# Expert weights in three transfers of 128 inner units each, in a kernel that runs a GRU scan and a mixture of experts side by side

**Trace summary.** The page is one execution under the profiler, slowest core; times in us unless marked ns, Lnnn a source line. Parts: engine busy times, 40 slices in busy tenths (PEclk is TensorE's granted clock), DMA queues, the critical chain, the costliest instruction groups (busy, mean ns, idle before and its releaser), DMA issues.

```text
span 2766.6 us, 153440 instructions
## 1 busy us (share of the span) xinstructions
PE 2143.1 (77%) x67948; PEld 1614.9 (58%) x68239; DVE 1712.8 (62%) x6676; ACT 1107.0 (40%) x3658; POOL 632.3 (23%) x1656
## 2 busy tenths in 40 slices
PE   7798987878888868777775877777777777777675
PEld 3333434357777756666654666666666666666564
DVE  5666657446666667666767866667766667664232
ACT  5456552633333323343432343343333343344343
POOL 3313201011111113211223231122411132322232
PEclk9899999989999999999999999999999999999899
DMA  4000000050011120333432043343333333235575
GB/s 173 33 18 17 18 2 2 3 182 22 31 39 43 40 91 24 125 131 133 137 120 82 5 136 125 121 155 114 116 129 112 135 124 103 99 127 204 202 275 208
DMA packets 92233, 273.44 MB, mean 99 GB/s; under 512 B 11568, under 2 KB 30384, under 8 KB 76464
## 3 DMA queue, kind: packets, MB, share of 16 engines
q1 hardware_dynamic: 82560, 214.98, 22.5%
q0 software_dynamic: 9008, 48.63, 5.2%
HBM read 201.44 MB, written 62.13 MB: 95 GB/s over the span
## 4 chain that ended last, share of the span: by engine, by line
DVE 29%; PE 29%; issue 13%; ACT 5%; DMA 2%; POOL 1%; DVEq 1%; POOLq 0%; ACTq 0%; SPq 0%
PE ps L1546 16%; PE ps L1577 6%; DVE turn L1403 4%; DVE npre L1406 4%; PE ps L1598 4%; DVE turn L1392 4%; DVE turn L1397 3%; ACT parts_h L1300 3%; DVE hst L1413 3%; DVE hst L1416 2%; DVE ur L1395 2%; DVE hnew L1414 2%; PE ps L1615 2%; DVE uz L1399 1%; DVE up L1386 1%
## 5 line engine op out<-in xcount | busy, mean ns | idle before, releaser
L1546 PE MATMUL ps<-whh,hst 128*8 128x128 f16 x49152 | 839.0, 223 | 390.5 <-DVE hst L1416 264.9
L1546 PEld LDWEIGHTS ps<-whh,hst 128*8 128x8 f16 x49152 | 713.5, 89 | 525.0 <-DVE hst L1416 360.4
L1187 POOL COPY hb<-hst 128x32 f16<-128x32 f16 x512 | 173.7, 339 | 1477.0 <-DVE hst L1416 1476.8
L1293 ACT ACTIVATE keep_r<-ur 128x16 f32<-128x16 f32 x512 | 118.3, 231 | 731.5 <-DVE ur L1395 731.5
L1577 PE MATMUL ps<-xT,bulk 128*128 128x128 f16 x5136 | 356.7, 224 | 51.1 <-issue 45.9
L1577 PEld LDWEIGHTS ps<-xT,bulk 128*128 128x128 bf16 x5136 | 316.7, 101 | 99.8 <-issue 53.2
L1392 DVE STREAM_TRANSPOSE turn<-ps 128x128 f32<-128x128 f32 x512 | 162.1, 317 | 181.0 <-PE ps L1546 176.1
L1386 DVE TENSOR_TENSOR up<-ps,sg 128x128 f32<-128x128 f32 x417 | 121.6, 292 | 240.7 <-ACT sg L1284 229.6
L1413 DVE TENSOR_TENSOR_SCAN hst<-keep_z,parts_h 128x32 f16<-128x32 f32 x512 | 115.2, 225 | 166.8 <-ACT parts_h L1300 166.7
L527 DVE TENSOR_REDUCE mx<-ps 128x2 f32<-128x256 f32 (+3 forms) x256 | 196.4, 818 | 33.9 <-PE ps L715 33.5
L432 ACT ACTIVATE stage<-ps,cs 128x1024 f32<-128x1024 f32 (+3 forms) x256 | 186.7, 790 | 73.1 <-PE ps L738 64.6
(11 more groups left out here) (191 smaller groups left out, 2956.6 us busy)
## 6 DMA issues: line engine op xcount, KB each, us to landing
bulk<-in_experts SPq DMA_DIRECT2D x90, 1152.0 KB, 6.1
taken<-rows_in SPq DMA_DIRECT2D x107, 256.0 KB, 4.0
rows_out<-yt SPq DMA_DIRECT2D x107, 256.0 KB, 2.2
rows_in<-taken SPq DMA_DIRECT2D x46, 256.0 KB, 3.4
gi_scratch<-bulk SPq DMA_DIRECT2D x72, 128.0 KB, 1.7
spare<-gi_scratch SPq DMA_DIRECT2D x36, 128.0 KB, 3.2
gi<-gi_scratch SPq DMA_DIRECT2D x36, 128.0 KB, 3.5
x2T<-in_xT SPq DMA_DIRECT2D x4, 1024.0 KB, 7.3
```

The source lines that it names most:

```text
L1546: mm = pe.matmul(ps[j * COLS:j * COLS + 2 * B, bank, 0:P], hst[:, 1 + 2 * B * k:1 + 2 * B * (k + 1)], whh[:, s, k, at:at + P], start=(k + ...
```

**Timings so far.**

| | before |
|---|---|
| median of 3 runs | 2760.56 us (2751.21 to 2767.84) |
| the profiled execution | 2768.56 us, span 2766.6 us |
| granted TensorE clock, mean | 0.957 |
| PE busy | 2143.1 us (77%), 67948 instructions |
| DVE busy | 1712.8 us (62%) |
| ACT busy | 1107.0 us (40%) |
| POOL busy | 632.3 us (23%) |
| 16 DMA engines | 273.44 MB, mean 99 GB/s |
| DMA share from 2650 to 2767 us | 0.68, 240 GB/s |
| expert loads | 90 by SP's queue, 27 by POOL's |

**Task.**

```python
# x (4, 512, 512) f32; attention with a sampled conditioning is added to x first
x = x + attn(cond(x, cond_2048), wq, wk, wv, wo)
# then a GRU over the 512 positions, state (4, 512), and an FFN of experts on its outputs
def cell(h, x):
    gi = x @ W_ih + b_ih
    gh = h @ W_hh + b_hh
    r = sigmoid(i_r + h_r); z = sigmoid(i_z + h_z)
    n = tanh(i_n + r * h_n)
    return (1.0 - z) * n + z * h
def mlp(x, w1, w2, w3):            # D = 512, inner I = 352
    return (silu(x @ w1.T) * (x @ w3.T)) @ w2.T
# E = 16 experts, TOPK = 2 per token by sigmoid(x @ gate.T), weights normalised;
# plus one shared mlp of inner size 704
y = shared_mlp(xf) + sum_e weight[:, e] * mlp(xf, w1[e], w2[e], w3[e])
x = x + y
```

**Change tried.** The inner units of each expert are stored in DRAM as three arrays instead of one, one for each 128 units, each with the rows of `up` and of `down` for its units. A buffer has three parts of 3,072 bytes per partition, each with a semaphore. A part is loaded after the `down` of the same chunk of the piece that had the buffer. The plan begins at most two parts in one step of the scan, one where the load is an indirect one, and three after the scan; the first may begin seven steps before the first group ends, instead of four. TensorE waits for each part before its chunk.

```diff
-UPW = 2 * (D // P) * HC * P
-ROW = UPW + HC * D
+UPW = 2 * (D // P) * P
+PART = UPW + D
+ROW = HC * PART
...
-        self.load = [max(self.end[0] - 4, 0 if m < WS else self.down[self.last_of_load[m - WS]] + 1) for m in range(self.loads)]
-        for m in range(1, self.loads):
-            self.load[m] = max(self.load[m], self.load[m - 1])
+        late = [False] * self.loads
+        for p in self.pieces:
+            late[p[4]] = p[1] is not None and p[2] >= E
+        self.load, at, begun = [], self.end[0] - 7, 0
+        for m in range(self.loads):
+            self.load.append([])
+            for hc in range(HC):
+                free = 0 if m < WS else self.down[self.last_of_load[m - WS] - HC + 1 + hc] + 1
+                if free > at or begun >= (3 if at >= S else 1 if late[m] else 2):
+                    at, begun = max(at + 1, free), 0
+                self.load[m].append(at)
+                begun += 1
...
-        weights = [bulk[:, n * ROW:(n + 1) * ROW].bitcast(BF16) for n in range(WS)]
+        weights = [[bulk[:, (n * HC + c) * PART:(n * HC + c + 1) * PART].bitcast(BF16) for c in range(HC)] for n in range(WS)]
...
-                    sp.wait_ge(down_done, plan.last_of_load[m - WS] + 1)
+                    sp.wait_ge(down_done, plan.last_of_load[m - WS] + 2 - HC + hc)
                 e = E + loads_of[m][3] if x is None else t
-                sp.dma_start(weights[m % WS], a["experts"][e * P:(e + 1) * P]).then_inc(weights_in[m % WS], 16)
+                sp.dma_start(weights[m % WS][hc], a["experts%d" % hc][e * P:(e + 1) * P]).then_inc(weights_in[m % WS][hc], 16)
...
-                pool.wait_ge(down_done, plan.last_of_load[m - WS] + 1)
-                nc.gpsimd.indirect_dma_start(out=weights[m % WS], out_offset=None, in_=a["experts"],
+                pool.wait_ge(down_done, plan.last_of_load[m - WS] + 2 - HC + hc)
+                nc.gpsimd.indirect_dma_start(out=weights[m % WS][hc], out_offset=None, in_=a["experts%d" % hc],
...
-                    if hc == 0:
-                        pe.wait_ge(*arrival(m))
-                        if x is not None:
-                            pe.wait_ge(turned_out, plan.job_of_tile[x] + 1)
-                stationary = weights[m % WS][:, 0:UPW].rearrange("p (w k i) -> p w k i", w=2, k=KT)
+                    pe.wait_ge(*arrival(m, hc))
+                    if hc == 0 and x is not None:
+                        pe.wait_ge(turned_out, plan.job_of_tile[x] + 1)
+                stationary = weights[m % WS][hc][:, 0:UPW].rearrange("p (w k i) -> p w k i", w=2, k=KT)
```

More of the change, by code:

```diff
@@ L989, in scan_and_ffn @@
         taken_in = [sem("taken_in0"), sem("taken_in1")]
-        weights_in = [sem("weights_in%d" % n) for n in range(WS)]
-        owner_in = [sem("owner_in%d" % n) for n in range(WS)]
+        weights_in = [[sem("weights_in%d_%d" % (n, c)) for c in range(HC)] for n in range(WS)]
+        owner_in = [[sem("owner_in%d_%d" % (n, c)) for c in range(HC)] for n in range(WS)]
         up_done, sg_done, up1_done, hidf_done, hid_hi, hid_lo, down_done = (
@@ L1057, in scan_and_ffn @@
         y_at = listed((y, i) for y, i in enumerate(plan.y_out))
-        load_at = listed((m, i) for m, i in enumerate(plan.load))
+        load_at = listed(((m, hc), plan.load[m][hc]) for m in range(plan.loads) for hc in range(HC))
         fetch_at = listed((x, i) for x, i in enumerate(plan.fetch))
@@ L1072, in chosen_late, with arrival @@
             return loads_of[m][1] is not None and loads_of[m][2] >= E
-        def arrival(m):
+        def arrival(m, hc):
             alike = [q for q in range(m % WS, m + 1, WS) if chosen_late(q) == chosen_late(m)]
-            return (owner_in if chosen_late(m) else weights_in)[m % WS], 16 * len(alike)
+            return (owner_in if chosen_late(m) else weights_in)[m % WS][hc], 16 * len(alike)
         block = ctx.enter_context(nc.Block())
@@ L1100, in gi_load, with load_weights @@
                 sp.dma_start(gi[blk % 2][:, m].rearrange("p b t -> p (b t)"), gi_dram[blk, :, m]).then_inc(gi_in[blk % 2], 16)
-            def load_weights(m):
+            def load_weights(m, hc):
                 g, x, t = loads_of[m][0:3]
@@ L1147, in _ @@
                     fetch(x)
-                for m in load_at[i]:
+                for m, hc in load_at[i]:
                     if not chosen_late(m):
-                        load_weights(m)
+                        load_weights(m, hc)
                 if i >= 1:
@@ L1216, in spread_rows, with load_weights @@
                                                  in_=rows[:, r % 2], in_offset=None).then_inc(spread[r % 2], 16)
-            def load_weights(m):
+            def load_weights(m, hc):
                 g, x, t = loads_of[m][0:3]
                 pool.wait_ge(routed, g + 1)
-                pool.wait_ge(down_done, plan.last_of_load[m - WS] + 1)
-                nc.gpsimd.indirect_dma_start(out=weights[m % WS], out_offset=None, in_=a["experts"],
+                pool.wait_ge(down_done, plan.last_of_load[m - WS] + 2 - HC + hc)
+                nc.gpsimd.indirect_dma_start(out=weights[m % WS][hc], out_offset=None, in_=a["experts%d" % hc],
                                              in_offset=bass.IndirectOffsetOnAxis(ap=owners[:, g % 2, t - E:t - E + 1], axis=0)).then_inc(
-                                                 owner_in[m % WS], 16)
+                                                 owner_in[m % WS][hc], 16)
             def gather(g, c):
@@ L1576, in up @@
                         moving = hb[:, g % 2, s, k, c * P:(c + 1) * P] if x is None else xT[:, x % 2, s * KT + k]
-                        mm = pe.matmul(accumulators(n)[:, w * P:(w + 1) * P], stationary[:, w, k, hc * P:(hc + 1) * P], moving,
+                        mm = pe.matmul(accumulators(n)[:, w * P:(w + 1) * P], stationary[:, w, k], moving,
                                        start=(w + k + s == 0), stop=(k == KT - 1 and s == 1), skip_group_check=True)
@@ L1595, in down @@
                 pe.wait_ge(hid_lo, n + 1)
-                at = UPW + hc * D
                 for s in range(2):
-                    mm = pe.matmul(ps[:, YB, :], hid[:, n % HIDS, s], weights[m % WS][:, at:at + D],
+                    mm = pe.matmul(ps[:, YB, :], hid[:, n % HIDS, s], weights[m % WS][hc][:, UPW:UPW + D],
                                    start=(opens and x is not None and s == 0), stop=False, skip_group_check=True)
@@ L1692 @@
            for w, sw in ((L0_ffn_w1, L0_ffn_sw1), (L0_ffn_w3, L0_ffn_sw3))]
-    ups = np.stack(ups, axis=1).transpose(0, 4, 1, 3, 2).reshape(E + PSEUDO, P, UPW)
+    ups = np.stack(ups, axis=1).transpose(0, 4, 1, 3, 2).reshape(E + PSEUDO, P, 2, KT, HC, P)
     downs = padded(np.concatenate([np.asarray(L0_ffn_w2).transpose(0, 2, 1), np.asarray(L0_ffn_sw2).T.reshape(PSEUDO, TOPI, D)]))
-    downs = downs.reshape(E + PSEUDO, HC, P, D).transpose(0, 2, 1, 3).reshape(E + PSEUDO, P, HC * D)
-    experts = np.concatenate([ups, downs], axis=2).reshape((E + PSEUDO) * P, ROW)
+    downs = downs.reshape(E + PSEUDO, HC, P, D)
+    experts = [np.concatenate([ups[:, :, :, :, c].reshape(E + PSEUDO, P, UPW), downs[:, c]], axis=2).reshape((E + PSEUDO) * P, PART)
+               for c in range(HC)]
     r = np.arange(P)
@@ L1713 @@
         "gate": rows(np.asarray(L0_ffn_gate_w).T[unit]),
-        "experts": experts,
+        "experts0": experts[0], "experts1": experts[1], "experts2": experts[2],
         "counters": np.stack([r[:, None] < r[None, :], np.ones((P, P), bool)], axis=1).astype(np.float16),
```

**After the run.** The kernel now needs 3.4% less time.

The changed kernel takes 2666.43 us (median of 4 runs, 2660.72 to 2672.66) against 2759.19 us (median of 4 runs, 2751.21 to 2767.84): a ratio of 0.9664, 95% interval 0.9623 to 0.9705, and 93 us less. The profiled execution has a span of 2659.5 us, 107.1 us less than the one before. The one before was the longest of its four, so differences between the two traces come out some 14 us too large in total.

The account below looks back on a forecast made before the run. The prediction took the kernel from step 128 as bound by the scan, then after 2512 us by the experts alone; 2760.6 - 45 (stalls) - 20 (tail) + 5 (POOL and SP) = about 2700 us, range 2660 to 2745.

Parts of the forecast that it names:

- Stalls in the scan from weight loads, through the fetch of instructions: Before the state matmuls: 111.4 us idle in 83 stalls, read as TensorE's instruction fetch standing behind the burst of a load.
- What the prediction says the engine holds ready: In the scan: a stall is what the instruction fetch is late beyond what TensorE holds ready; no size given for it.
- The burst should last some 4 us instead of 6: In the scan: with at most two thirds of a load begun per step, a burst of weight traffic shortens this much.
- 45 us for the stalls: In the scan: stalls shrink by more than a third, taken as 45 us of the 109 saved.
- the third that was expected to go: In the scan: the shorter burst should shrink the stalls by more than a third.
- 20 us in the tail: After the scan: reloading each part after its own 128 units and waiting for it alone saves 20 of 44 us.
- 5 us for POOL and SP: Charge of 5 us for 54 more indirect loads on POOL (53 us) and 180 more issues on a mostly idle SP queue.
- the way to a slower kernel that was named: In the scan: stalls only spread out, POOL loads delay gate copies about 0.5 us in 50 steps: 2785 us; slower 0.06.

Follow-up runs that it names:

- the trace with small packets: The kernel before with its 90 loads on SP's queue still one transfer each, but in 3,072-byte pieces instead of 9,216: 2756.40 us, ratio 1.0006.

**Why the prediction was right, and where its sum was off.**

**The main cause.** One large transfer of weights, 1152 KB, held back the next 256 instructions of TensorE in the middle of the scan, and in the tail TensorE waited for all of it where it needed a third. Both fell with the transfer cut in three and its parts begun apart: stalls before the state matmuls from 111.4 to 66.0 us, waits for weights in the tail from 46.9 to 20.6. With the cut alone, all three begun together and waited for together, the kernel took 0.9921 of its time before; with the wait for each part too, 0.9807; with the three begins spread over three steps 0.9671; the change as it is, 0.9655 to 0.9664. With no weight loads at all but the first four it took 0.9280, which is the room that loads had: the change took not quite half of it.

**The direction and the range held.** 2700 us was forecast (2660 to 2745), 2666.43 was measured. The forecast gain was 60 us, the measured one 93.

**Stalls in the scan from weight loads, through the fetch of instructions: right.** The prediction read 111 us of unexplained idle time before the state matmuls as loads delaying TensorE's instructions. With the loads left out it fell to 18 us. An extra transfer put into a stretch without loads stopped a row of state matmuls for 3.08 us, 7.2 us after its issue; so did one from DRAM to DRAM (3.29 us), so a write into SBUF is not needed for it. The fetch itself is in the records: instructions come in packets of 16,384 bytes, one for every 256 instructions of TensorE, the stalls of 1 us and more stand a multiple of 256 instructions apart, and all 50 in the trace before end 1.18 to 1.59 us after a packet has landed. What the prediction says the engine holds ready shows in the trace with small packets: when a packet landed, 132 instructions before it, in the middle of the seams without such a stall, had not begun, and at most 2 at 42 of 45 stalls. That the packets share the 16 DMA engines with the loads is on the page of the kernel before: it counts 1.3% of the engines' time for their queue, 22.5% for the one with SP's transfers. What stays an inference is where the packet is held: that it stands behind the load's share on its own DMA engine no record names, only that it starts late and then takes its usual 0.97 us (the one at the stall of 2.72 us lands 0.44 us after the last packet of the load).

**"The burst should last some 4 us instead of 6" because at most two parts begin per step: the failed step.** Without that limit the kernel took 0.9701 (0.9658 to 0.9744), with one part per step 0.9642 (0.9599 to 0.9684), and as changed 0.9655 (0.9625 to 0.9686): no difference that can be told, at most about half a per cent. What acted here is how many bytes one transfer carries, and that the begins fall into different steps. Three transfers begun in the same step, so the same burst, already cut the stalls from 111 to 78 us when each part was waited for, and to 90 when all three were waited for together (four traces with one transfer have 96.5 to 111.4 us). That the burst counts as well was right: spreading the three gained another 1.4%. But reloading a part after its own chunk spreads them without any limit. Six transfers instead of three took the kernel from 0.9655 to 0.9578.

**It is not the packet.** Packets of 3,072 bytes in one transfer left the kernel at 1.0006 (0.9982 to 1.0031), and packets of 1,536 bytes in three transfers at 0.9662 beside 0.9655. An engine's share of one transfer goes with the runs: cutting rows left it as large (72 KB per engine, an estimate: 1152 divided by 16) and changed nothing, cutting the transfer made it 24 and then 12 KB by the same estimate and helped each time (0.9921 with three begun and waited for together; 0.9578 with six beside 0.9655 with three). Why that share should count, no run shows.

**45 us for the stalls: the line came out, the term was short.** The stall line of the state matmuls fell by 45.4 us. That it hit 45 is in part luck, since the third that was expected to go was reasoned from the limit per step. The scan shortened by 79 us in the traces. Stalls of 0.25 us and more at any matmul of the scan fell from 132.6 to 69.7 us, which is 63, since those in front of `up`, `down` and the transposes were left out of the sum. (Shorter ones are not counted: the trace before misses some matmuls of `down`, and that shows as 39 us of gaps of up to 0.3 us.) The rest was not foreseen at all: behind a long stall the granted clock was often lower (0.66 over 5 us behind the one of 2.72 us; 25 of the 27 stretches at 0.5 stand about such an end), and the mean over the scan rose from 0.96 to 0.99. The state and `up` matmuls of the whole run, equal in number, took 1176.0 us instead of 1195.7. The two, 63 and 20 us, roughly make up the 79, but no run changed the clock alone.

**20 us in the tail: 30 measured, and by another way than argued.** The prediction laid half of it on the earlier reload. With reloads as late as before, but each part waited for alone, the tail was already 223.9 us against 250.9 before and 221.3 after the change. With the same three transfers waited for together it was 266.9 us. So it is the wait for each part that shortens the tail, by up to 43 us between these two traces (the medians of the two kernels lie 37 us apart), while cutting the transfer alone made it 16 us longer.

**5 us for POOL and SP: nothing seen.** The wait of VectorE for the gate copies of POOL is 3.1 us in two cases on either side, so the way to a slower kernel that was named, delayed gate copies, did not open, and 54 more indirect loads by POOL left no trace there. No run priced them alone.

What stays open: why the scan keeps 66 us of stalls with three transfers and 61 with six, and how much of the remaining distance to 0.9280 smaller transfers could still bring.

**What to carry to other kernels.**

- An idle time called issue in the middle of a run of matmuls that waits for nothing can be a late fetch of instructions behind a large transfer: see whether the same instruction stalls in two executions, whether the stalls stand a fixed number of instructions apart, and whether they end behind a packet of the queue for instructions (here 35 of 42 at the same matmul, multiples of 256 apart, 1.18 to 1.59 us behind a packet); and count them once with the transfers left out (here 18.1 us instead of 111.4).
- Where an engine runs a long unrolled program beside large loads, cut the loads into several transfers, begin them in different steps, and let the consumer wait for each part (0.9671 here). Cutting rows inside one transfer did nothing here (1.0006). If the consumer still waited for all of it, the cut gave 0.8% instead of 1.9% here.
- A stall of TensorE may cost more than its length: behind the one of 2.72 us the granted clock was 0.66 over 5 us, though no run changed the clock alone. Estimate with the clock of the rows beside it.

**What the runs showed of the hardware that was not expected.**

- The size of a transfer counted here (0.9578 with six, 0.9655 with three), and that of its packets didn't, from 9,216 to 1,536 bytes: 0.9655 against 0.9662, and 1.0006 for a single transfer. With transfers of 1152 KB the scan has 49 stalls of 1 us and more, with 192 KB 18, though the second kernel also begins them apart.
- TensorE's instructions came in packets for 256 of them, and each stall of 1 us and more in the scan before ended 1.18 to 1.59 us after one had landed. At 42 of the 45 stalls in the trace with small packets it had at most 2 instructions left to begin when the packet landed.
- DMA load by itself did not bring long stalls of TensorE here. At the start of the scan the kernel before writes 46 times 256 KB one behind the other; the window of 10 us reads:

```profile
585.00:595.00 10.00, 8.20 (x256) 6.73 (x244) 5.79 (x27) 3.23 (x15) 2.10 (x6) 0.71 1.00 368
```

  The DMA engines are busy all the time, at 368 GB/s, and PE's waits from 570 to 600 us hold one stall labelled issue, of 0.9 us, while 1152 KB at 218 GB/s came with one of 2.72. TensorE runs fewer matmuls and weight loads there (50 per us, against 58 from 1130 to 2440 us), so the two are not quite alike.
- The passage from one packet of instructions to the next was nearly hidden where no large transfer ran. From 600 to 985 us the state matmuls of the kernel before had 2.4 us of stalls, the longest 0.7 us; in the trace with small packets 3 to 252 instructions had not yet begun, 132 in the middle, when the packet for the next 256 landed.
